# A fused transformer block: the first keys and queries, the order of loads, and the two ends in smaller pieces

**Profile.** One profiled execution on the slowest core, in us unless ns is written; L12 is line 12 of the kernel. 1 busy time (PEld: TensorE's weight loads), 2 busy tenths in 40 slices (PEclk: granted clock), 3 DMA queues, 4 the chain that ended last, 5 costly groups with the idle time before them and its releaser, 6 DMA issues.

```text
span 549.2 us, 10880 instructions
## 1 busy us (share of the span) xinstructions
PE 490.8 (89%) x3392; PEld 333.2 (61%) x3392; DVE 375.1 (68%) x1090; ACT 270.0 (49%) x625; POOL 243.3 (44%) x264
## 2 busy tenths in 40 slices
PE   7878898999899999989999699999989989999860
PEld 4425655666576666757777456667556757777540
DVE  3789999988989976564443557776859584444561
ACT  3447886998787884523333325433233423434210
POOL 5407318249314062374334456455635565333330
PEclk9999998999999999999999899999989999999985
DMA  9942000121012232364335464212231446333663
GB/s 328 415 142 49 18 13 13 52 66 40 17 63 79 77 119 68 117 193 136 106 107 167 79 120 66 60 39 78 79 115 59 143 139 181 98 105 101 222 228 132
DMA packets 43591, 60.83 MB, mean 111 GB/s; under 512 B 5648, under 2 KB 38096, under 8 KB 42768
## 3 DMA queue, kind: packets, MB, share of 16 engines
q1 hardware_dynamic: 33552, 38.30, 22.3%
q0 software_dynamic: 9984, 21.83, 13.3%
HBM read 28.89 MB, written 25.00 MB: 98 GB/s over the span
## 4 chain that ended last, share of the span: by engine, by line
PE 58%; DVE 25%; DMA 6%; issue 5%; ACT 4%; POOL 1%; SPq 0%; POOLq 0%; ACTq 0%; DVEq 0%
PE PS L1046 14%; PE PS L1063 10%; DVE smax L1344 5%; PE PS L936 4%; PE PS L913 3%; PE PS L1055 3%; PE PS L995 3%; PE PS L1092 3%; PE PS L1027 2%; DMA kbd<-ys 2%; PE PS L951 2%; DVE n_stat L1271 2%; PE PS L857 2%; PE PS L938 2%; PE PS L984 1%
## 5 line engine op out<-in xcount | busy, mean ns | idle before, releaser
L1731 POOL DMA_INDIRECT ys<-yo,xin x78 | 75.7, 971 | 116.3 <-DVE yo L1567 110.3
L1046 PE MATMUL PS<-wexp,xTt 128*128 x312 | 109.4, 474 | 1.9 <-ACT xTt L1231 1.0
L1344 DVE TENSOR_REDUCE smax<-PS 128x1 f32<-128x512 f32 (+3 forms) x176 | 102.9, 635 | 7.3 <-PE PS L915 6.6
L1193 ACT ACTIVATE prob<-PS 128x512 f16<-128x512 f32 (+1 forms) x176 | 94.7, 561 | 25.4 <-PE PS L938 18.5
L1716 POOL DMA_INDIRECT xs<-xn,pos x64 | 62.8, 981 | 65.4 <-DVE pos L1441 49.0
L1063 PE MATMUL PS<-wexp,hT 88*128 x312 | 83.1, 390 | 1.1 <-ACT hT L1243 0.9
L1554 DVE SCALAR_TENSOR_TENSOR sg<-th,PS 128x176 f32<-128x176 f32 x78 | 26.2, 336 | 68.8 <-ACT th L1237 68.1
L913 PE MATMUL PS<-kbd,qT 128*128 128x512 f16 (+1 forms) x176 | 63.0, 364 | 8.6 <-DVE smax L1344 5.5
L1046 PEld LDWEIGHTS PS<-wexp,xTt 128*128 128x128 f32 x312 | 56.1, 193 | 23.7 <-issue 5.3
L936 PE MATMUL PS<-qT,kbd 128*128 128x512 f16 (+3 forms) x256 | 64.0, 301 | 1.4 <-ACT prob L1193 0.7
L1063 PEld LDWEIGHTS PS<-wexp,hT 88*128 88x128 f32 x312 | 56.4, 195 | 13.2 <-issue 4.7
(11 more groups left out here) (202 smaller groups left out, 830.3 us busy)
## 6 DMA issues: line engine op xcount, KB each, us to landing
xin<-xs SPq DMA_DIRECT2D x78, 129.0 KB, 2.1
kbd<-ys SPq DMA_DIRECT2D x10, 512.0 KB, 5.1
wexp<-in_experts SPq DMA_DIRECT2D x4, 1216.0 KB, 18.4
xs<-zeros SPq DMA_DIRECT2D x32, 129.0 KB
xn<-xn SPq DMA_DIRECT2D x8, 512.0 KB, 3.3
xall<-ys POOLq DMA_DIRECT2D x6, 512.0 KB, 6.1
xall<-in_x SPq DMA_DIRECT2D x4, 512.0 KB, 7.6
out<-xall SPq DMA_DIRECT2D x4, 512.0 KB, 4.0
```

The source lines that it names most:

```text
L1046: mm = pe.matmul(PS[:, bank, 0:2 * FI], xTt[:, j % NXT, kc * P:(kc + 1) * P], wexp[:, bass.ds(expert[f, j], 1), kc * 2 * FI:(kc + 1) * 2 * FI]
L1193: act.activation(prob[:, u % NPR, 0:nr * w], PS[:, bank, 0:nr * w], ACT.Exp, scale=ATT_SCALE)\
L1344: dve.tensor_reduce(smax[:, i, REP * g + r0:REP * g + r0 + nr], PS[:, bank, 0:nr * w].rearrange("p (r w) -> p r w", r=nr), AX.X, ALU.max). ...
L1731: pool.indirect_dma_start(ys[f], bass.IndirectOffsetOnAxis(xin[:, j % NXIN, D + 1:D + 2].bitcast(I32), axis=0), yo[:, j % NYO], None).then ...
```

**Old kernel.**

| what | value |
| --- | --- |
| timed runs | 550.21 us median of 3 (550.17 to 554.88) |
| profiled execution | 551.02 us, its span 549.2 us |
| PE, DVE, ACT, POOL busy | 490.8, 375.1, 270.0, 243.3 us of the span |
| mean granted TensorE clock | 0.971 |
| wexp load (4 DMAs, issued at 5.89 us) | 1216.0 KB each, median 18.4 us from issue to landing |
| attention's share of the timeline | first score matmul at 30.09 us |

**Reference program.**

```python
x = x + attn_a(layernorm(x))     # 16 query heads, 4 key groups, head width 16, f16 products
x = x + ffn(layernorm(x))        # 8 experts, the best 2 for each position, 256 -> 176 -> 256, silu gate
x = x + attn_b(layernorm(x))     # memory read: elu(q) + 1, 4 banks of 16x16 a head, mixed by softmax weights
x = x + ffn(layernorm(x))        # the same experts again

# attn_a
q, k, v = xh @ wq + bq, xh @ wk + bk, xh @ wv + bv
q, k = rmsnorm(q, qs), rmsnorm(k, ks)          # over the 16 channels of a head
q, k = rope(q) * 16 ** -0.5, rope(k)
logits = einsum('btgrh,bsgh->bgrts', q, k) * 16 ** -0.5, causal
out = softmax(logits) @ v, then @ wo + bo
```

**Change tried.** For batch 0 x is loaded in two halves, and the reciprocal square root of the first norm is made on ScalarE (Ln, then Exp) in place of GpSimd's power; ScalarE and VectorE normalize two tiles each, and the transposed x is copied out in two halves by the two engines. In every batch the work on queries and keys is cut in two parts: part 0 holds the keys and the queries of group 0 (8 of 20 heads), part 1 the other 12; GpSimd's steps are so cut, and some of them again in halves of the tiles. Group 0's keys of batch 0 are placed by ScalarE and VectorE straight from PSUM, with a transpose of their own for VectorE, and by no DMA. The experts' weights load behind the keys' DMAs; the output weights move to the late pack. The final rows are fetched, added and stored in halves. The planner's durations, its warm window, its patience and the NUDGE table (not shown) change too.

```diff
+KEYS = slice(REP, REP + NG)
+PARTS = (slice(0, REP + NG), slice(REP + NG, NQK))
+QUERIES = (slice(0, REP), slice(REP + NG, NQK))
+QUERY_HEADS = (slice(0, REP), slice(REP, NH))
+
+TURNED = ((0,), (1,), (2, 3))
...
-    WARM_FROM, WARM_UNTIL, WARM_GAP, WARM_STEP = 3.0, 30.0, 0.5, 0.2
-    HOP, PATIENCE = 0.05, 0.075
+    WARM_FROM, WARM_UNTIL, WARM_GAP, WARM_STEP = 4.3, 20.0, 0.5, 0.23
+    HOP, PATIENCE = 0.05, 0.022
...
+        if engine == PE:
+
+            behind = (*behind, *(s for s in after if s[0] == PE))
+            after = [s for s in after if s[0] != PE]
...
+def applies(b, i):
+
+    return DVE if b == 0 and i >= NT // 2 else ACTE
...
+    for p in range(2):
+        last = [(p0, "queries", b - 1, p)] if b else []
+        w.add(POOL, r(), (1.75, 2.05)[p], "sines", b, p, after=made + [(POOL, "constants")] + last)
+        w.add(e, r(), ((0.75, 0.95), (1.3, 1.75))[b > 0][p], "cosines", b, p, after=made + [(POOL, "constants")] + last)
+        w.add(ACTE, r(), (0.53, 0.75)[p], "square", b, p, after=made + [(p0, "mean_square", b - 1, p)] * (b > 0))
+        w.add(e, r(), ((0.85, 1.1), (2.2, 2.7))[b > 0][p], "mean_square", b, p, after=[(ACTE, "square", b, p)])
+        w.add(ACTE, r(), 0.45, "inv_rms", b, p, after=[(e, "mean_square", b, p)] + last)
+        w.add(e, r(), ((0.65, 0.92), (1.55, 2.1))[b > 0][p], "rotate", b, p, after=[(POOL, "sines", b, p), (e, "cosines", b, p)])
...
+            if b == 0:
+                w.add(PE, r(), 0.23, "first_keysT", after=[(e, "keys", b)], behind=[(PE, "keysT", b)], banks=m,
+                      emptied=(DVE, "place_keys"))
+                for a in (ACTE, DVE):
+                    w.add(a, r(), 1.0, "place_keys", after=[(PE, "keysT" if a == ACTE else "first_keysT", *[b] * (a == ACTE)),
...
+            w.add(SP, rank + 0.1 * k, 0.75, "fetch", f, b, k, after=rows + ([(DVE, "join", *JOINED[n - 2], 1)] if n >= 2 else [])
+                  + [(SP, "fetch", f, b, 0)] * k, lands=3.3)
...
+        w.add(DVE, rank, 1.34, "join", f, b, h, after=[(SP, "fetch", f, b, h)],
...
+    w.add(SP, -999, 1.2, "load_x", 0, lands=2.6)
+    w.add(SP, -998, 0.5, "load_x", 1, behind=[(SP, "load_x", 0)], lands=2.8)
+    w.add(SP, -997, 0.5, "constants", behind=[(SP, "load_x", 1)], lands=5.2)
+    w.add(SP, -996, 4.0, "load_late", behind=[(SP, "constants")], lands=11.0)
+    w.add(SP, unit(2), 2.0, "load_experts", behind=[(SP, "place_keys", 0, NG - 1)], lands=20.0)
...
-FIRST_PACK = {"ident": (P,), "wqkv": (KC, QKV), "bqkv": (QKV,), "mask": (P,), "nscale": (2, 2, HD),
-              "turns": (2, NT, HD), "wo": (KC, D), "bo": (D,)}
-LATE_PACK = {"wr": (KC, NE), "iota": (NE,), "base": (NE,), "before": (P,), "steps": (16,), "upto": (SEGS, SEGS),
+FIRST_PACK = {"ident": (P,), "wqkv": (KC, QKV), "bqkv": (QKV,), "nscale": (2, 2, HD), "turns": (2, NT, HD), "mask": (P,)}
+LATE_PACK = {"wo": (KC, D), "bo": (D,), "wr": (KC, NE), "iota": (NE,), "base": (NE,), "before": (P,), "steps": (16,), "upto": (SEGS, SEGS),
...
-                        sp.dma_start(fetched[:, n % 2, k], ys[f][2 * S * b:2 * S * (b + 1)]
-                                     .rearrange("(i p k) c -> k p i c", i=NT, k=2)[k]).then_inc(fetched_rows[n % 2], 16)
+                        rows = ys[f][2 * S * b:2 * S * (b + 1)].rearrange("(i p k) c -> k p i c", i=NT, k=2)
+                        for k in range(2):
+                            sp.dma_start(fetched[:, n % 2, k, 2 * h:2 * h + 2], rows[k][:, 2 * h:2 * h + 2])\
+                              .then_inc(fetched_rows[n % 2][h], 16)
...
+                        b, h = a
+                        combined(sp, 1, b, h + 1)
+                        t = b * NT + 2 * h
+                        sp.dma_start(out_v[b][:, 2 * h:2 * h + 2], xall[:, t:t + 2]).then_inc(stored, 16)
...
+                    elif kind == "first_keysT":
+
+                        pe.wait_ge(k_ready, 1)
+                        bank = room(pe, kind)
+                        for i in range(NT):
+                            mm = pe.transpose(bank16(bank)[0:QROW, i * P:(i + 1) * P], ka[:, i, 0], ident_h[:])
+                        mm.then_inc(filled[bank], 1)
...
+                    elif kind == "f_pow":
+                        act.wait_ge(f_var, 2)
+                        act.activation(f_rstd[:], f_veps[:], ACT.Ln).then_inc(act_step, 1)
+                        act.wait_ge(act_step, 1)
+                        act.activation(f_rstd[:], f_rstd[:], ACT.Exp, scale=-0.5).then_inc(f_rstd_ready, 1)
+                    elif kind == "place_keys":
+
+                        bank = made(act, "keysT", 0)
+                        act.wait_ge(kbd_cleared, 1)
+                        for r in range(REP // 2):
+                            act.activation(kbd[r * QROW:(r + 1) * QROW, 0, r], bank16(bank)[0:QROW, 0:S], ACT.Copy)\
+                               .then_inc(keys_placed[0], 32)
...
+                    elif kind == "f_apply":
+                        _, i = a
+                        dve.wait_ge(f_rstd_ready, 1)
+                        ins = dve.tensor_scalar(xh[:, i], xall[:, i], f_mv[:, i, 0:1], f_rstd[:, i:i + 1],
+                                                ALU.subtract, ALU.mult)
...
+                        bank = made(dve, "first_keysT")
                         dve.wait_ge(kbd_cleared, 1)
                         for r in range(REP // 2, REP):
-                            dve.tensor_copy(kbd[r * QROW:(r + 1) * QROW, 0, r], kT[0:QROW, 0]).then_inc(keys_placed[0], 16)
+                            ins = dve.tensor_copy(kbd[r * QROW:(r + 1) * QROW, 0, r], bank16(bank)[0:QROW, 0:S])
+                        ins.then_inc(taken[bank], 1)
...
-                        pool.tensor_tensor(rota[:, :, 0:NH], v[:, :, 0:NH], turned(0, 0, NH), ALU.mult)
-                        link(pool.tensor_tensor(rota[:, :, NH:], v[:, :, NH:], turned(0, 1, NG), ALU.mult))
+                        if p == 0:
+                            pool.tensor_tensor(rota[:, :, KEYS], v[:, :, KEYS], turned(0, 1, NG), ALU.mult)
+                            link(pool.tensor_tensor(rota[:, :, QUERIES[0]], v[:, :, QUERIES[0]], turned(0, 0, REP), ALU.mult))
+                        else:
+                            for t in TILE_HALVES:
+                                last = pool.tensor_tensor(rota[:, t, QUERIES[1]], v[:, t, QUERIES[1]],
+                                                          turned(0, 0, NH - REP, t), ALU.mult)
+                            link(last)
                     elif kind == "rotate":
-                        link(pool.tensor_tensor(rota[:], rota[:], rotb[:], ALU.add))
+                        b, p = a
+                        for t in TILE_HALVES:
+                            last = pool.tensor_tensor(rota[:, t, PARTS[p]], rota[:, t, PARTS[p]], rotb[:, t, PARTS[p]], ALU.add)
+                        link(last)
...
...
```

More of the change, by code:

```diff
@@ L79 @@
 NPR = 6
+TILE_HALVES = (slice(0, NT // 2), slice(NT // 2, NT))
 OUTPUT_BANKS = (5, 6)
[L85 to L91, removed]
+NUDGE = {("apply", 0): 4.5, ("bank_shift",): -3, ("combT", 2): 0.5, ("combT", 3): -18, ("cosines", 1): 12,
+         ("den", 2): 7, ("den", 3): -0.5, ("down", 0): 1, ("f_apply", 2): -14, ("f_turn", 3): -27,
+         ("first", 0): 2, ("first", 1): 24, ("first", 2): 24, ("first", 3): -3, ("gate_up", 0): 4.2,
+         ("gate_up", 1): -4, ("hidden", 1): -6, ("inv_rms", 2): -6, ("keys", 2): 3, ("keysT", 2): 26,
+         ("main", 0): 14, ("main", 2): -1, ("main", 3): -3.7, ("mean_square", 1): -15, ("mean_square", 2): -7,
+         ("mean_square", 3): -3, ("mem_out", 1): 11, ("mem_out", 3): -4, ("mq", 1): -40, ("outT", 1): -23,
+         ("place", 0): 13, ("presets",): -2, ("project", 2): 15, ("qkv", 2): 14, ("qkv", 3): -1,
+         ("queriesT", 2): -3, ("rank", 0): -4, ("second", 2): -5, ("shift", 2): 28, ("shift", 3): 1,
+         ("shiftedT", 1): 10, ("shiftedT", 3): 8, ("sines", 1): 6, ("square", 1): 21, ("stats", 1): -24,
+         ("turn", 1): -17, ("v", 1): -5, ("v", 2): 9, ("v", 3): 39, ("values", 1): 4, ("values", 3): -11,
+         ("xT", 0): 54, ("xT", 1): 1}
 class Work:
-    WARM_FROM, WARM_UNTIL, WARM_GAP, WARM_STEP = 3.0, 30.0, 0.5, 0.2
-    HOP, PATIENCE = 0.05, 0.075
+    WARM_FROM, WARM_UNTIL, WARM_GAP, WARM_STEP = 4.3, 20.0, 0.5, 0.23
+    HOP, PATIENCE = 0.05, 0.022
     TAIL = {"PE": 0.16, "ACT": 0.1, "DVE": 0.09, "POOL": 0.04, "SP": 0.0}
@@ L192, with halves, group_turn @@
 F_BANKS, S_BANKS, M_BANKS, TAIL_BANKS = (0, 1, 2), (3, 4), (7,), (7, 5, 6)
+FIRST_BANKS = (0, 1, 2, 7, 3, 4)
 def rotates(b):
     return POOL if b else DVE
+def applies(b, i):
+    return DVE if b == 0 and i >= NT // 2 else ACTE
+def halves(b):
+    return ((0, NT // 2), (NT // 2, NT)) if b == 0 else ((0, NT),)
+def group_turn(g):
+    return next(n for n, groups in enumerate(TURNED) if g in groups)
 def front(w, b, ranks):
     r = lambda: next(ranks)
-    m = F_BANKS + M_BANKS if b == 0 else M_BANKS
+    m = M_BANKS if b else FIRST_BANKS
+    e, root = rotates(b), POOL if b else ACTE
```

(98 more changed lines are left out.)

316 lines of the change are left out of this document (161 added, 155 removed).

**Outcome.** The edit saved 2.7% of the run time.

| what | before | after |
| --- | --- | --- |
| timed runs | 550.19 us median of 4 | 535.96 us median of 4 (534.62 to 539.37) |
| ratio, 95% interval | | 0.9733, 0.969 to 0.9777 |
| profiled execution, span | 551.02, 549.2 us | 536.22, 534.4 us |
| PE, DVE, ACT, POOL busy | 490.8, 375.1, 270.0, 243.3 us | 483.7, 373.3, 269.3, 248.5 us |

14.2 us are gone.

The account below looks back on a forecast made before the run. It took a serial chain to bound the start, VectorE to be nearly full until 60 us and TensorE fuller from there. Its sum was 550.2 - 6 - 1.5 - 2 = about 541 us, range 534.5 to 546.5 us.

Parts of the forecast that it names:

- the start and from idle time in attention: Start and attention: VectorE's work starting about 4 us earlier and about 2 us of its idle time closing, 6 us.
- GpSimd's shorter steps: Attention batches: shorter GpSimd steps should shorten VectorE's stretched shifts, 1 to 2 us, entered as 1.5 us.
- the halves at the end: Kernel's end: last fetch in halves, one join hidden behind the second fetch and a shorter store, 2 us.
- The first score should come about 10 us earlier: Start up to attention's first score at 30.09 us: serial chain shortened by about 10 us, not all reaching the end.
- the DMA that placed group 0's keys: Before the first score: this DMA goes, replaced by copies of about 1 us.
- Ahead of the products: Start: less waiting for warm matmuls, no GpSimd power and half the normalizing gone, 3.5 us off.
- Some 3 us less of VectorE's work before the keys: Batch 0's start: with 8 of 20 heads in part 0, some 3 us less VectorE work precedes the keys.
- A lead of 6 us at 60 us, the same from there to the end: From 60 us TensorE is the fuller engine, and everything behind moves up by attention's lead, 6 us.
- an earlier start of VectorE's work: Attention: VectorE's work on queries and keys starts earlier, about 4 us of attention's lead.
- The reordered ranks: Middle of the kernel: reordered ranks may move the time by some us either way.

**Why the prediction was right in its time and wrong in where the time came from.**

The forecast was 541 us with a range of 534.5 to 546.5 us, against 535.96 us measured. The direction and the range held. That is partly luck, as the terms were off both ways: 6 us were forecast from the start and from idle time in attention, and the lead was 1.8 us where they should have shown; GpSimd's shorter steps and the halves at the end, forecast at 1.5 and 2 us, took 6.5 and 2.8 us alone; and the second expert layer, forecast at nothing, added 4.7 us of lead.

**The main cause is the length of GpSimd's instructions in attention, and it was under-sized.** The forecast gave shorter GpSimd steps 1 to 2 us. With only those steps cut into pieces, in the old kernel and the old order, the kernel took 544.38 against 550.91 us (ratio 0.9865, 0.9814 to 0.9916): 6.5 us, nearly half of the 14.2. No run put the long steps back into the changed kernel. A VectorE shift of 0.23 us that started 0.02 us behind a GpSimd product of 2.13 us took 2.20 us and ended 0.09 us behind it. With the pieces it took 0.38 us, the 32 instructions of the shifts 10.3 us in place of 14.6, and TensorE's wait on the maxima behind them fell from 5.5 to 2.6 us. The Trainium skill's page "SBUF — State Buffer", section "Who interferes with whom", states that a VectorE instruction with two SBUF inputs contends with a GpSimd instruction that reads SBUF, and calls the hold on the port pair that they share "an exclusive lock". The trace agrees: the shift ends 0.09 us behind the GpSimd product. The row maxima, which read PSUM, kept their average of 682 ns with the long steps and with the pieces. The step that failed is the sum: the stretch of one shift was seen, but neither how many steps of the shifts met such a GpSimd step (three more took 1.48, 1.88 and 1.51 us in place of 0.19) nor TensorE's wait behind each was counted, though the waits were there to be read.

**"The first score should come about 10 us earlier" was wrong: it came 3.6 us earlier, at 26.50 us.** One part of that sum held: without the DMA that placed group 0's keys, 4.37 us in place of 6.62 lie between the keys and the first score, which is 2.3 of the 3.6 us. Three parts failed.
- Ahead of the products 3.5 us were forecast and 2.6 came. VectorE's last normalizing step, which the transposes wait for, stood in its order behind the cast of the identity, and that waited for the constants: it started at 8.76 us in place of 7.37.
- The forecast kept TensorE's clock. The planner put only 15 matmuls of ones there in place of 40, TensorE was idle from 6.95 to 9.64 us, and then the granted clock was 0.50, which is 1.2 GHz, until 19 us. The first product pair took 0.85 us against 0.50. With 24 such matmuls there and more up to 30 us (the old warm window, all else the same) the clock stayed at 1.00 until 21 us, the rope work began 2.6 us earlier, the first score 1.9 us earlier, and the kernel took 533.69 us, 2.3 us less. The ratios' intervals overlap (0.9634 to 0.974 and 0.969 to 0.9777); by the traces 1.9 us of it are there at the last join.
- "Some 3 us less of VectorE's work before the keys" was wrong too: from the start of the rope work to the keys it is 5.40 us, against 5.93. VectorE's order puts the cosines (1.07 us) and the sum of squares (0.95 us) of the other 12 heads ahead of the keys, and a 32-column scaling took 0.83 us beside GpSimd.

**A lead of 6 us at 60 us, the same from there to the end, was wrong: it was 1.8 us at 64 us, 8.1 us at the end of attention and 14.0 us at the last join.** The forecast took an earlier start of VectorE's work of about 4 us and about 2 us of its idle time. VectorE is nearly full there, as was forecast, and the idle time did close (1.0 us in place of 3.2 from the start of its rope work to the last shift of batch 0). But the rope work started only 0.81 us earlier, and VectorE's work in that stretch grew by 1.1 us (46.63 against 45.53 us), which the forecast had at nothing. From there on the lead did not stay the same: it grew by another 6.3 us within attention, and GpSimd's steps cut into pieces had alone won 5.7 us by attention's end in the old kernel. The granted clock was also at half again at 27 to 29 us; what that cost is not split off.

**The second expert layer was forecast at nothing and added 4.7 us of lead.** A wait of TensorE of 3.4 us on the load of one expert tile, at 522.58 us, is gone in the changed kernel. With the fetches, joins and stores in halves alone it stayed, at 2.9 us, and with pieces and halves together at 3.5 us. The changed kernel loads and orders its steps in another way there; which of that took the wait away was not tried, so this cause stays open.

**Halves of the end: 2 us forecast, and in the wrong place.** With only the fetches, joins and stores in halves the old kernel took 548.12 against 550.91 us (ratio 0.9925, 0.9895 to 0.9954), 2.8 us. By its trace 2.2 us of its lead is there before the memory layer, where the last join step ahead of it starts at 302.40 in place of 304.05 us; the forecast looked only at the last fetch and store. In the changed kernel the stretch behind the last silu step, to the end of the span, is no shorter than before but for 0.4 us: four writes of GpSimd stand close behind each other there (0.96 us each, 1.27 us apart), where two did before, and the last took 4.25 us to land in place of 2.41.

**The reordered ranks are no source of their own.** With the table of rank shifts emptied in both, the old steps took 572.13 us and the new ones 552.0 us, so the new steps, with the planner's durations and patience that came with them, are worth 20.1 us without any table; the tables are worth 21.2 and some 16 us.

Pieces and halves together, in the old kernel, gave 540.70 us (ratio 0.983, 0.9777 to 0.9884), 9.7 of the 14.2 us. The other 4.7 us are not split by a run. By the traces of this kernel and the changed one the first score is 3.8 us apart, but the first silu step of the second expert layer only 0.8 us and the last one 5.6 us; so they come for the most part in the second expert layer, and little of them is the start's. That the experts' weights load later was not tried by itself.

**What to carry to other kernels.**

When VectorE and GpSimd work beside each other in SBUF, lay the two timelines side by side and look for short VectorE instructions that end with a long GpSimd one. Cutting the long ones cost GpSimd 6.3 us of busy time here (249.6 against 243.3 us) and gave the kernel 6.5 us. Whatever makes a start shorter must be checked against TensorE's granted clock, as an idle time of 2.7 us there was followed by matmuls at half speed for 10 us. A lead at an early mark is not yet a lead at the end: of 3.8 us that the changed kernel led the old one with pieces and halves by at the first score, 0.8 us were left at the start of the second expert layer. A table of ranks that was searched for one structure should be judged by emptying it on both sides, or its worth is taken for that of the steps: here the steps were worth 20.1 us without a table on either side.

**What the runs showed of the hardware that was not expected.**

- A VectorE instruction that reads one SBUF tile was held by GpSimd like one that reads two: scalings of 16 columns (0.19 us) took 1.48, 1.88 and 1.51 us and ended 0.05 to 0.06 us behind a GpSimd instruction.
- After TensorE had been idle for 2.69 us its granted clock was at 0.53 to 0.50 from 9 to 19 us. The Trainium skill's page "TensorE: Matmul & The Clock Gate", section "What's actually happening", names the two levels, 1.2 GHz for an array that has been idle and 2.4 GHz for a busy one; the trace agrees, with 0.50 behind the idle time and 1.00 to 21 us where 24 matmuls of ones filled it. But the kernel before was idle for 2.63 us ahead of its first score, at 30.09 us, and kept 1.00 to 44 us. So these runs give no length of idle time that is safe or that is too long.
- Halving a transfer far from halved its time: the fetches landed 5.1 us (median) after issue at 512 KB in the kernel before and 4.3 us at 256 KB in the changed one, the stores 4.0 and 2.7 us. With the halves alone in the old kernel they were 3.9 and 3.4 us.
